# First step of a pipelined graph-convolution kernel: Newton step ahead of the next group's statistics, a later root, and four products of zeros

### Which function is being tuned?

```python
h = jnp.maximum(_layernorm(x, axis=-1), 0.0)
# xn = transpose(h): nodes first
x_norm = xn / jnp.maximum(jnp.linalg.norm(xn, axis=-1, keepdims=True), 1e-12)
mean_sim = jnp.einsum('nbl,mbl->nm', x_norm, x_norm) / B
...
An = dinv[:, None] * A * dinv[None, :]
xw = jnp.einsum('nbl,lo->nbo', xn, weight)
out = jnp.einsum('sd,sbl->dbl', An, xw) + bias
return x + out
```

### What was edited?

In step 0 VectorE does the Newton step and the shift of group 0 first, and the statistics of group 1 behind them. In step 1 ScalarE takes the root behind the first square instead of ahead of it. In step 2 TensorE does two products of zeros, added to the similarity banks, behind each of the two sums of squares. Nothing else differs.

```diff
@@ ScalarE, first_half
+                def take_root():
+                    act.wait_ge(power_ready, q + 1)
+                    nc.scalar.activation(root[:, i % 2], power[:, q], ACT.Sqrt).then_inc(root_ready, 1)
+
+                late = 1 <= i <= 1
                 if new:
                     relu(0)
-                if i < NG + LEAD:
-                    act.wait_ge(power_ready, q + 1)
-                    nc.scalar.activation(root[:, i % 2], power[:, q], ACT.Sqrt).then_inc(root_ready, 1)
+                if i < NG + LEAD and not late:
+                    take_root()
                 if new:
                     square(0)
+                if late:
+                    take_root()
+                if new:
                     relu(1)
@@ VectorE, first_half
-                if i + 1 < NG:
+                undivided = i <= 0
+                if 1 <= i and i + 1 < NG:
                     bn_stats(q + 1, i + 1, 0)
                 if live:
                     dve.wait_ge(root_ready, q + 1)
                     newton[0]()
-                if i + 1 < NG:
+                if not undivided and i + 1 < NG:
                     bn_stats(q + 1, i + 1, 1).then_inc(stats_ready, 1)
...
-                if i + 1 < NG:
+                if not undivided and i + 1 < NG:
                     dve.wait_ge(stats_ready, q + 2)
...
+                if i == 0:
+                    bn_stats(q + 1, i + 1, 0)
+                if undivided:
+                    bn_stats(q + 1, i + 1, 1).then_inc(stats_ready, 1)
+                    dve.wait_ge(stats_ready, q + 2)
                 if i + 1 < NG:
                     for j in range(G):
                         last = nc.vector.bn_aggr(mean_var[:, (i + 1) % 4, j], stats[:, (i + 1) % 2, j])
@@ TensorE, first_half
                     if 0 <= i - 2 < NG:
                         sum_squares(j)
+                    if i - 2 < 1:
+                        add_zeros(2)
...
+            def add_zeros(count):
+                for k in range(count):
+                    nc.tensor.matmul(gram[k % 3][:], zeros[:, 0:P], zeros[:], start=False, stop=False,
+                                     skip_group_check=True)
```

### Where does the old version spend its time?

One profiled execution on the slowest core, in us unless ns is written; L12 is line 12 of the kernel. 1 busy time (PEld: TensorE's weight loads), 2 busy tenths in 40 slices (PEclk: granted clock), 3 DMA queues, 4 the chain that ended last, 5 costly groups with the idle time before them and its releaser, 6 DMA issues.

```text
span 371.5 us, 11068 instructions
## 1 busy us (share of the span) xinstructions
PE 350.3 (94%) x3254; PEld 233.4 (63%) x3254; DVE 244.4 (66%) x698; ACT 238.9 (64%) x402; POOL 214.7 (58%) x205
## 2 busy tenths in 40 slices
PE   2389999999999999999998999999999999999996
PEld 0368888787888888899996444444444444444442
DVE  4888888888888856799856545455554545555442
ACT  1998999898989893488889444444344443444430
POOL 0689999999999998210303535444443444434430
PEclk9999999999999999999999999999999999999999
DMA  7353343344333114000000365566655576656722
GB/s 231 124 163 116 123 159 113 113 116 153 126 113 113 57 38 189 2 2 4 2 4 2 113 223 184 197 188 226 217 183 195 195 226 204 193 190 203 226 113 113
DMA packets 26450, 50.64 MB, mean 136 GB/s; under 512 B 1728, under 2 KB 1856, under 8 KB 26432
## 3 DMA queue, kind: packets, MB, share of 16 engines
q1 hardware_dynamic: 26432, 50.40, 41.4%
HBM read 33.62 MB, written 16.78 MB: 136 GB/s over the span
## 4 chain that ended last, share of the span: by engine, by line
PE 91%; ACT 3%; DMA 2%; DVE 2%; issue 1%; SPq 0%; ACTq 0%; DVEq 0%
PE gram L1006 11%; PE gram L1008 11%; PE gram L1007 11%; PE gram L909 10%; PE bank L873 8%; PE gram L916 6%; PE gram L914 6%; PE cross L911 4%; PE own_bank L1008 4%; PE own_bank L1006 4%; PE own_bank L1007 4%; DMA x_ring<-in_x_dram 2%; PE bank L937 2%; PE bank L938 2%; PE bank L939 2%; PE small L892 2%
## 5 line engine op out<-in xcount | busy, mean ns | idle before, releaser
L335 POOL TENSOR_TENSOR parts<-wide,parts 128x512 f32 x64 | 74.0, 1159 | 101.7 <-ACT parts L413 101.7
L413 ACT ACTIVATE parts<-wide 128x512 f32 (+1 forms) x64 | 40.4, 634 | 85.4 <-DVE wide L823 85.4
L315 POOL TENSOR_TENSOR parts<-wide,parts 128x512 f32 (+1 forms) x64 | 75.4, 1182 | 4.1 <-ACT parts L376 4.1
L834 DVE SCALAR_TENSOR_TENSOR h_ring<-gram,out_scale,x_ring 128x512 f32<-128x512 f32 x48 | 36.0, 751 | 63.4 <-PE gram L1008 63.4
L909 PE MATMUL gram<-parts 128*128 (+4 forms) x256 | 76.5, 300 | 0.0
L310 POOL TENSOR_TENSOR squares_lo<-squares 128x512 f16<-128x512 f32 x64 | 68.0, 1062 | 11.2 <-ACT squares L370 11.2
L1006 PE MATMUL gram<-an_hi,parts 128*128 128x512 f16 x192 | 72.8, 379 | 1.5 <-ACT parts L409 1.5
L1008 PE MATMUL gram<-an_lo,parts 128*128 128x512 f16 x192 | 72.8, 379 | 0.0
L1007 PE MATMUL gram<-an_hi,parts 128*128 128x512 f16 x192 | 72.8, 379 | 0.0
L911 PE MATMUL cross<-parts 128*128 (+1 forms) x256 | 56.1, 219 | 0.0
L362 ACT ACTIVATE h_ring<-x_ring,shift,inv 128x512 f32<-128x512 f32 x64 | 51.2, 799 | 3.7 <-DVE shift L553 3.7
(11 more groups left out here) (149 smaller groups left out, 683.9 us busy)
## 6 DMA issues: line engine op xcount, KB each, us to landing
x_ring<-in_x_dram SPq DMA_DIRECT2D x63, 512.0 KB, 3.9
out_dram<-h_ring SPq DMA_DIRECT2D x31, 512.0 KB, 3.0
x_ring<-in_x_dram SPq DMA_DIRECT2D x2, 256.0 KB, 2.7
out_dram<-h_ring SPq DMA_DIRECT2D x2, 256.0 KB, 2.1
w<-in_adj_dram SPq DMA_DIRECT2D x1, 64.0 KB, 6.1
bias_t<-in_L_gnn_bias_dram SPq DMA_DIRECT2D x1, 0.5 KB, 6.4
```

The costliest lines, as they stand in the source:

```text
L315: nc.gpsimd.tensor_tensor(parts[:, b, 1, :], wide[:, k], parts[:, b, 0, :], ALU.subtract).then_inc(lo_ready, 1)
L335: nc.gpsimd.tensor_tensor(parts[:, b, 1, :], wide[:, k], parts[:, b, 0, :], ALU.subtract).then_inc(xw_lo, 1)
```

### What were the times without the change?

| what | us |
|---|---|
| median of 3 runs (lowest, highest) | 374.11 (373.03, 375.49) |
| the profiled execution: its time, its span | 373.27, 371.5 |
| PE busy in the span | 350.3 (94%) |
| DVE busy | 244.4 (66%) |
| ACT busy | 238.9 (64%) |
| POOL busy | 214.7 (58%) |

### What was expected?

The prediction took a serial chain to set the pace in the first ten microseconds, and GpSimd's work per group from the fifth step; 374.1 less 1.0, zeros giving nothing, made 373.1 us, range 371.6 to 374.2.

### Did it help?

The kernel needs nearly the same time, 0.28% less.

| what | before | after |
|---|---|---|
| median, us (lowest to highest, 22 runs each) | 374.11 (372.24 to 375.49) | 372.92 (372.01 to 374.31) |
| the profiled execution: its time, its span | 373.27, 371.5 | 372.81, 370.9 |
| PE busy in the span | 350.3 (94%) | 352.6 (95%) |
| DVE, ACT, POOL busy | 244.4, 238.9, 214.7 | 244.3, 239.2, 214.9 |

The ratio of the times is 0.9972, 95% interval 0.9960 to 0.9984: the kernel became 0.28% faster, 1.05 us of 374.11, between 0.6 and 1.5 us; the two medians lie 1.19 us apart. The page's slices differ by more than a tenth only at the left edge.

What follows compares the result with a forecast made beforehand.

Steps and rivals of the forecast that it cites:

- the first ReLU would start near 6.6 us: First steps: without the wait for the second load and the wedged statistics, the first ReLU starts 2.6 us earlier than 9.23.
- Most of the 2.6 us can't be kept: First steps: the second group's statistics still start at 7.11 us, so the 2.6 us gained at the first ReLU mostly goes.
- The sum: Second group: statistics from 7.11 us, twice 0.69 us, to 8.5; second root near 9.0, about 1 us earlier.
- The zeros bring nothing: TensorE at the start: the products of zeros fall into idle time and are given no gain.
- The way to slower: Four products of zeros, some 1.9 us, delay the first group's sums; second ReLU waits behind the root; 375.5 us.
- what it moves should reach the end undiminished: Whole kernel: later steps run as before, 0.9 to 1.2 us ahead, and the earlier start carries through to the end.
- GpSimd busy without a gap from the fifth step on: From the fifth step: GpSimd never idle, 20.00 us of 20, TensorE next with 19.77; work per group sets the period.

### Why was the prediction right, and where it was not?

The forecast was 373.1 us in a range of 371.6 to 374.2; measured were 372.92 us beside 374.11, 0.28% less (0.16 to 0.40%, by the ratio; the medians alone give 0.32%). That the time came within 0.2 us of the forecast is partly luck, as the kernel before had medians of 374.11 and 373.58 us in two sets of runs; the gain of about 1 us is what the forecast got right.

**The cause of the gain is the Newton step ahead of the statistics.** Before, VectorE did the Newton step of the first group behind statistics of the second, which waited for a load. The prediction said that the reciprocal of group 0 needn't wait for the second load, and that the first ReLU would start near 6.6 us instead of 9.23; it started at 6.66. With that reorder on VectorE alone, neither the late root nor the zeros, the kernel took 372.60 us beside 373.58, 0.32% less by the ratio (0.16 to 0.47%), 0.26% by the medians: the gain of the whole change. With the late root added, and still no zeros, it took 372.55 us.

**Most of the 2.6 us can't be kept, as said, and the reason held.** In five of the six traces the second group's statistics start when their load lands, which no reorder moves. What the change saves is the time from there to the second root: the first group's Newton step, shift and ReLU no longer lie between. It was 2.84 us in the traces with the old order and 1.79 to 1.81 us in those with the new one. The sum put this at about 1 us (second root near 9.0); it is 1.03 to 1.05. GpSimd's first split of a scaled tile (its subtraction that follows ScalarE's rounding, L315), from which the GpSimd-bound stage runs, comes 0.9 to 1.2 us sooner after those statistics start. The gain has a limit that the prediction didn't name: in one trace with the new order (that with five more products of zeros, in steps 3 and 4) the load was early, the statistics at 6.48 followed the shift at 6.40 with no wait for it, and the second root came at 8.27, only 0.7 us ahead of the old order's 8.97 with the load read at 6.13.

**The zeros bring nothing, as said.** Alone in the kernel before they gave 373.62 us beside 373.58 (0.22% less to 0.12% more); the change without them gave 0.37% less than before (0.21 to 0.54%), with them 0.28%. In the trace of the change, in two pairs behind the sums of squares (with some 3 us between the second pair's end and the next broadcast), they left the clock at 1.2 GHz: the broadcast of norms at 15.69 takes 1.97 us, as before, where one at 2.4 GHz takes 1.04.

```profile
11.72 1.01 PE L938 MATMUL gram<-zeros 128*128 128x512 f16 x2
...
15.69 1.97 PE L886 MATMUL bank<-ident,inv 128*128 128x128 f32 x8 [0.57 <-DVE inv L497]
```

The way to slower that the prediction named was zeros that hold up the sums and a second ReLU that waits behind the root for a load. The zeros held up no sum: ahead of the second tile's sums TensorE stood 0.85 us idle, waiting for GpSimd. The wait behind the root is there, but small: ScalarE stood 0.60 us idle ahead of the root, and the second ReLU behind it still started at 8.85 us, 1.8 us earlier than before (10.62).

**The step that the traces of before and after don't bear out: "what it moves should reach the end undiminished".** The prediction had GpSimd busy without a gap from the fifth step on, by a row of 60 to 80 us; with the change it wasn't, between 20 and 30 us. In the profiled pair 1.17 us came in at the first split (0.19 of it from the earlier load) and 0.6 came out at the end. TensorE's first tile of similarities began 1.16 us earlier, but its clock rose at nearly the same moment, near 24.5 us before and 24.6 after; the tile ran longer at 1.2 GHz, the broadcast of norms for the third group gained only 0.59 us, and GpSimd stood 0.47 us idle ahead of its fifth split, which waits for that broadcast.

That the clock makes the gap is shown by the traces of all six kernels that ran. The later the clock rose behind the first split, the later the third broadcast, and the gap follows that: none where the broadcast starts 4.93, 5.75 and 5.99 us behind the first split, 0.47, 0.72 and 0.92 us where it starts 6.57, 6.82 and 7.01 us behind it. With TensorE kept occupied by five more products of zeros up to the first tile, the clock was up before it and the gap was gone. The kernel before was itself only 0.11 us short of a gap.

**Whether that loss stands in the medians is open.** With the clock raised early in the profiled run, the kernel took 372.46 us, 0.32% less than before (0.17 to 0.47%), no better than without; but that interval is 1.1 us wide, so that half a microsecond won back isn't excluded. The three kernels with the reorder and without those later zeros (the change, the change without any added zeros, the VectorE reorder alone) gained 1.05 to 1.4 us by their ratios and 1.0 to 1.2 by their medians, the full 1 us and not half, though each interval reaches down to 0.6 to 0.8. A reading that fits is that the moment of the rise differs from execution to execution, so that single traces show a loss that medians don't. In four traces the second broadcast started within 0.1 us (19.67 to 19.77), and the clock rose at 22.9, 24.6, 25.2 and 25.7 us. The two traces with the largest gaps, 0.72 and 0.92 us, came from executions 0.4 and 0.6 us above the medians of their kernels. But those are four kernels with one trace each, and in the three with the new order and a gap it rose 4.9 to 5.9 us behind the start of that broadcast, in the two with the old order 3.2 and 3.7 us behind it: whether the order of the work or the single execution sets the moment isn't shown.

### What carries over to other kernels?

In a pipeline that is bound by work per group later on, a reorder of the first step is worth what it moves the start of the bound stage, not what it moves the first operation: look for the next input that arrives on its own time (here a load, 2.6 us became 1.0). A gain near 0.3% is read from many runs (12 to 35 a kernel here, with intervals of 0.12 to 0.17% each way). A pair of traces gives the mechanism, but its difference in time also depends on when loads landed and when the clock rose in those two executions; compare distances from one event, such as the start of the statistics behind the load, not absolute times.

### What did the runs show of the hardware?

- The second load (512 KB, issued with two others from 1.67 to 3.12 us) was read first between 6.13 and 7.11 us in the six traces, though the loads are issued at the same times. Between the two kernels with the old order, 0.98 us there became 1.09 us at the fifth split and 1.1 us of span.
- TensorE's clock rose at 22.9, 24.6, 25.2 and 25.7 us in four executions in which the same sequence (a broadcast, then a tile of similarities) began at 19.67 to 19.77 us, and near 24.5 us in one in which it began at 20.84. The Trainium skill, "TensorE: Matmul & The Clock Gate", section "What's actually happening", says that the chip's look at TensorE's activity runs on freely and doesn't begin anew with a kernel, so that the point of the rise varies. The traces agree that it varies, by 2.8 us here, where that section has half a microsecond either way; what sets it in each execution they don't show.
- The profile's granted clock doesn't hold this rise: it reads 1.00 from 20 to 24 us in the traces of before and after, while after the change products of 256 columns start 0.21 us apart there (1.2 GHz), and before it two of them start 0.11 us apart at 24.57 (2.4 GHz).
- With ScalarE's root ahead of the first square, GpSimd's first split of squares started 1.4 us later than with the root behind it (9.67 for 8.29), and its first split of a scaled tile only 0.1 us later (19.63 for 19.52): the waits between the steps absorbed it.
